# A fused adaLN block on one core: another weight layout, a rearranged last attention tile, and VectorE's order inside each tile

**Trace summary.** One profiled execution on the slowest core, in us unless ns is written; L12 is line 12 of the kernel. 1 busy time (PEld: TensorE's weight loads), 2 busy tenths in 40 slices (PEclk: granted clock), 3 DMA queues, 4 the chain that ended last, 5 costly groups with the idle time before them and its releaser, 6 DMA issues.

```text
span 1398.3 us, 18556 instructions
## 1 busy us (share of the span) xinstructions
PE 1350.7 (97%) x6710; PEld 1103.2 (79%) x6710; DVE 861.4 (62%) x1225; ACT 650.7 (47%) x933; POOL 561.2 (40%) x398
## 2 busy tenths in 40 slices
PE   7899999988889999999999999999999999999998
PEld 5677777766668888888888888788888888888887
DVE  6788888865665555555463655665555555463646
ACT  5577777777553333333333445453333333333411
POOL 1877777743351313323232336561313323232312
PEclk8999999999999999999999999999999999999999
DMA  6322222133411211202020313231211202020102
GB/s 250 122 91 90 90 90 90 60 121 120 143 34 42 68 62 36 82 15 82 15 82 15 112 45 113 76 113 42 72 51 46 82 15 82 15 82 15 67 0 97
DMA packets 91422, 102.43 MB, mean 73 GB/s; under 512 B 68960, under 2 KB 69504, under 8 KB 84864
## 3 DMA queue, kind: packets, MB, share of 16 engines
q1 hardware_dynamic: 91392, 102.05, 22.6%
HBM read 51.69 MB, written 33.57 MB: 61 GB/s over the span
## 4 chain that ended last, share of the span: by engine, by line
PE 79%; DVE 10%; ACT 4%; issue 2%; POOL 2%; DMA 2%; SPq 0%; DVEq 0%; ACTq 0%; POOLq 0%
PE bank L1225 26%; PE bank L1227 25%; PE bank L1226 25%; DVE banks_r L1046 3%; DVE inv_norm L1034 1%; DMA over_x<-xn_bits_scratch 1%; PE bank L1296 1%; ACT up_w_hi L720 1%; POOL up_w_lo L493 1%; DVE ln_raw L868 1%; DVE bank L1004 1%; DVE combT_lo L1015 1%; PE bank L1308 1%; ACT xn L553 1%; DMA x_ring<-in_x_dram 1%
## 5 line engine op out<-in xcount | busy, mean ns | idle before, releaser
L1129 DVE TENSOR_TENSOR h_act<-bank,silu_g 128x512 f32<-128x512 f32 x128 | 88.1, 690 | 407.7 <-PE bank L1227 380.7
L499 POOL TENSOR_TENSOR hs_lo<-h_abs,hs_hi 128x512 fp32r<-128x512 f32 x124 | 170.1, 1401 | 377.7 <-ACT hs_hi L755 377.7
L755 ACT ACTIVATE hs_hi<-h_abs 128x512 fp32r<-128x512 f32 x124 | 72.8, 628 | 325.7 <-DVE h_abs L1170 202.8
L447 POOL TENSOR_TENSOR h_lo<-h_raw,h_hi 128x512 fp32r<-128x512 f32 x64 | 123.2, 1955 | 248.1 <-ACT h_hi L738 248.1
L1225 PE MATMUL bank<-h_hi,up_w_hi 128*128 128x512 f32 x512 | 200.3, 391 | 8.7 <-DVE up_w_lo L1022 6.8
L1225 PE MATMUL bank<-h_hi,gate_w_hi 128*128 128x512 f32 x512 | 201.2, 393 | 4.7 <-POOL h_lo L447 3.1
L1226 PE MATMUL bank<-h_lo,gate_w_hi 128*128 128x512 f32 x512 | 200.2, 391 | 0.0
L1227 PE MATMUL bank<-h_hi,gate_w_lo 128*128 128x512 f32 x512 | 200.0, 391 | 0.0
L1226 PE MATMUL bank<-h_lo,up_w_hi 128*128 128x512 f32 x512 | 199.7, 390 | 0.0
L1227 PE MATMUL bank<-h_hi,up_w_lo 128*128 128x512 f32 x512 | 199.7, 390 | 0.0
L1225 PE MATMUL bank<-down_w_hi,hs_hi 128*128 128x512 f32 x496 | 192.9, 389 | 0.0
(11 more groups left out here) (148 smaller groups left out, 2501.4 us busy)
## 6 DMA issues: line engine op xcount, KB each, us to landing
x_ring<-in_x_dram SPq DMA_DIRECT2D x8, 1024.0 KB, 4.8
x_scratch<-x_ring SPq DMA_DIRECT2D x8, 1024.0 KB, 3.9
xn_bits_scratch<-set_up_stage SPq DMA_DIRECT2D x8, 1024.0 KB, 4.3
over_x<-x_scratch SPq DMA_DIRECT2D x8, 1024.0 KB, 5.0
acc_scratch<-over_x SPq DMA_DIRECT2D x8, 1024.0 KB, 3.9
over_x<-acc_scratch SPq DMA_DIRECT2D x8, 1024.0 KB, 4.9
out_dram<-over_x SPq DMA_DIRECT2D x7, 1024.0 KB, 3.9
w_raw<-in_w_gate_dram SPq DMA_DIRECT2D x4, 1024.0 KB, 5.3
```

What stands on the lines that cost most here:

```text
L447: nc.gpsimd.tensor_tensor(h2_lo[:, k], h2_raw[:, k], h2_hi[:, k].bitcast(F32), ALU.subtract).then_inc(h2_lo_done, 1)
L499: nc.gpsimd.tensor_tensor(hs_lo[:, j], h_abs[:, j], hs_hi[:, j].bitcast(F32), ALU.subtract).then_inc(hs_lo_done, 1)
L755: nc.scalar.activation(hs_hi[:, j], h_abs[:, j], ACT.Copy).then_inc(hs_hi_done, 1)
L1129: nc.vector.tensor_tensor(h_act[:, cc, j], bank[2 * (j % 2) + 1][:], silu_g[:, j % 2], ALU.mult).then_inc(h_done, 1)
```

**Old kernel.**

| what | value |
|---|---|
| median of three runs | 1401.11 us (1399.98 to 1402.62) |
| profiled execution, its own time | 1400.13 us |
| its span in the trace | 1398.3 us |
| TensorE busy | 1350.7 us (97%) |
| VectorE busy | 861.4 us (62%) |
| ScalarE busy | 650.7 us (47%) |
| GpSimd busy | 561.2 us (40%) |
| attention part, loop tile | 36.0 us each |
| stretch of the last attention tile and the first items | 292 to 424 us |

**Task.**

```python
# x: 4 x 1024 x 512 float32, i.e. 8 tiles of 512 tokens
sa, ca, ga, sb, cb, gb = six rows per batch of silu(c) @ wmod   # ga, gb kept away from zero
h = layernorm(x) * (1 + ca) + sa
sigma_q = elu(h @ Wq.T) + 1                       # 16 heads of 32
a = einsum('bhsd,nhde->nbhse', sigma_q, memories) / clip(sigma_q . memory_norms)
combined = sum over the 4 banks n of softmax(bank_weights) * active * a
x = x + ga * (combined @ Wo.T)
h = layernorm(x) * (1 + cb) + sb
g = silu(h @ w_gate) * (h @ w_up)                 # 512 -> 2048
g = the 2 largest of each 4 neighbours by |g|, the others set to 0
out = x + gb * (g @ w_down)
```

**Change tried.** The wrapper reorders the columns of `w_gate` and `w_up` inside each chunk of 512, so that the column of neighbour j and group p stands at j*128+p instead of p*4+j, and the splits read their staging buffer in order. Tile 0 loads and splits the first gate chunk at its end; `gate_w[0]` gets storage of its own, and `mem_raw` shares that of `combined`. In the last tile the first tile's bits load earlier, the joins and `h2_high` are spread over the subtiles, GpSimd makes the low half of blocks 0 and 1 and VectorE that of blocks 2 and 3, and the up chunk is split in subtile 0. The weights of chunk 1 and the second tile's bits are loaded in another order, and two joins of the second tile stand ahead of the second item's silu. In every tile VectorE scales the third subtile ahead of the second norm's statistics, and splits `combT` of the second subtile ahead of gating the first; ScalarE takes the second norm's square root in subtile 2.

```diff
--- before.py
+++ after.py
@@ -76,6 +76,8 @@
 
         w_raw = ctx.enter_context(nc.sbuf_tensor("w_raw", [P, K * CH], F32))
         mods = ctx.enter_context(nc.sbuf_tensor("mods", [P, 4, K, B], F32))
+        gate_w, up_w, down_w = [None] * SLOTS, [None] * SLOTS, [None] * SLOTS
+        gate_w[0] = [ctx.enter_context(nc.sbuf_tensor(f"gate_w0_{half}", [P, K, J, P], F32R)) for half in ("hi", "lo")]
 
 
         with ExitStack() as phase_a:
@@ -110,7 +112,7 @@
             wo_hi = sba("wo_hi", [P, K, D], F32R)
             wo_lo = sba("wo_lo", [P, K, D], F32R)
             ga_all = sba("ga_all", [P, B, D])
-            mem_raw = sba("mem_raw", [P, K, NB, DH])
+            mem_raw = combined[:].rearrange("p k (n e) -> p k n e", n=NB)
 
             xn2 = sba("xn2", [P, S, D])
             set_up_stage = sba("set_up_stage", [P, S, D])
@@ -145,13 +147,12 @@
         def in_halves(name, shape):
             return [sbb(f"{name}_hi", shape, F32R), sbb(f"{name}_lo", shape, F32R)]
 
-        gate_w, up_w, down_w = [None] * SLOTS, [None] * SLOTS, [None] * SLOTS
-        gate_w[0] = in_halves("gate_w0", [P, K, J, P])
         up_w[0] = in_halves("up_w0", [P, K, J, P])
+        gate_w[1] = in_halves("gate_w1", [P, K, J, P])
         h2_raw = sbb("h2_raw", [P, K, T])
-        h2_hi = sbb("h2_hi", [P, K, T], F32R)
         with ExitStack() as first_tile:
             bitsT_first = first_tile.enter_context(nc.sbuf_tensor("bitsT_first", [P, K, 2, T], U16))
+        h2_hi = sbb("h2_hi", [P, K, T], F32R)
         h2_lo = sbb("h2_lo", [P, K, T], F32R)
         silu_g = sbb("silu_g", [P, 2, T])
         over_x1 = sbb("over_x1", [P, 2, S, D])
@@ -169,7 +170,6 @@
         over_x1_rest = over_x1[:, 1]
         gb_row = over_x1_rest[:, 0]
         bitsT = over_x1_rest[:, 1:3].bitcast(U16).rearrange("p k (h n) -> p k h n", h=2)
-        gate_w[1] = in_halves("gate_w1", [P, K, J, P])
         up_w[1] = in_halves("up_w1", [P, K, J, P])
         down_w[0] = in_halves("down_w0", [P, J, D])
         down_w[1] = in_halves("down_w1", [P, J, D])
@@ -230,7 +230,7 @@
             hi, lo = (gate_w, up_w, down_w)[m][c % SLOTS]
             raw = w_stage(c, m)
             if m < 2:
-                raw = raw.rearrange("q k (p j) -> q k j p", j=J)
+                raw = raw.rearrange("q k (j p) -> q k j p", j=J)
             return hi, lo, raw
 
 
@@ -269,7 +269,7 @@
                 sp.dma_start(wq_raw, wqT.rearrange("(k p) n -> p k n", p=P)).then_inc(wq_in, 16)
                 sp.dma_start(bank_sb[:], bank_w.partition_broadcast(P)).then_inc(norm_in, 16)
                 sp.dma_start(norm_raw[:], norm_hd.rearrange("(k p) n -> p k n", p=P)).then_inc(norm_in, 16)
-                sp.dma_start(mem_raw[:], mem_hd.rearrange("(k p) n e -> p k n e", p=P)).then_inc(norm_in, 16)
+                sp.dma_start(mem_raw, mem_hd.rearrange("(k p) n e -> p k n e", p=P)).then_inc(norm_in, 16)
                 load_mod(GA, x_ring[:, place(2)])
                 sp.dma_start(set_up_stage[:], woT.rearrange("(k p) n -> p k n", p=P)).then_inc(wo_in, 16)
                 sp.dma_start(x_ring[:, place(1)], x_t[1]).then_inc(x_in[place(1)], 16)
@@ -289,6 +289,7 @@
                 sp.dma_start(ga_all[:, b], gate_dram[0, b].partition_broadcast(P)).then_inc(ga_in, 16)
             sp.wait_ge(wa_lo, 1)
             load_mod(CB, set_up_stage[:])
+            sp.dma_start(w_stage(0, 0), w_dram(0, 0)).then_inc(w_in[RANK[0, 0]], 16)
 
             def store_x1(t):
                 sp.wait_ge(x1_done, 4 * t + 4)
@@ -310,8 +311,7 @@
             for t in range(1, NT):
                 if t == NT - 1:
 
-                    sp.wait_ge(sigma_done, 4 * NT)
-                    sp.wait_ge(x1_out, 16 * (t - 1))
+                    sp.wait_ge(h1_lo_done, 4 * NT)
                     sp.dma_start(bitsT_first[:].rearrange("p k h n -> p (k h) n"), bits_dram[0],
                                  transpose=True).then_inc(bits_in, 16)
                 store_x1(t - 1)
@@ -320,28 +320,25 @@
                     sp.wait_ge(x1_out, 16 * t)
                     sp.dma_start(x_ring[:, place(t + 2)], x_t[t + 2]).then_inc(x_in[place(t + 2)], 16)
                 if t == 1:
-                    load_w((0, 0))
-                if t == NT - 1:
                     sp.wait_ge(w_lo_dve, 1)
                     load_w((0, 1))
-
+                if t == NT - 1:
                     sp.wait_ge(xn2_done, 4 * t)
                     sp.wait_ge(x1_out, 16 * t)
                     load_w((1, 1))
+                    sp.wait_ge(w_lo_dve, 2)
+                    load_w((1, 0))
                 store_bits(t - 1)
-            sp.wait_ge(w_lo_dve, 2)
-            load_w((1, 0))
             store_x1(NT - 1)
+            sp.wait_ge(xn2_done, 4 * NT)
+            sp.wait_ge(x1_out, 16 * NT)
+            load_bits(1, 0)
             store_bits(NT - 1)
 
 
             sp.wait_ge(w_lo_dve, 3)
             load_w((0, 2))
-            sp.wait_ge(w_lo_pool, 1)
-            load_w((1, 2))
             sp.wait_ge(w_lo_dve, 4)
-            sp.wait_ge(x1_out, 16 * NT)
-            load_bits(1, 0)
 
             def load_y(src, tile):
                 sp.dma_start(y, src[tile]).then_inc(y_in, 16)
@@ -355,6 +352,8 @@
             load_y(x1_t, 0)
             sp.wait_ge(bits_joined, 6)
             load_bits(1, 1)
+            sp.wait_ge(w_lo_pool, 1)
+            load_w((1, 2))
             sp.wait_ge(bits_joined, 8)
             load_bits(2, 0)
             with sp.Fori(1, NT - 2) as t:
@@ -441,8 +440,8 @@
                     nc.gpsimd.tensor_tensor(h1_lo[:, k], h1_full[:, k], h1_hi[:, k].bitcast(F32),
                                             ALU.subtract).then_inc(h1_lo_done, 1)
 
-            def h2_low(t2):
-                for k in range(K):
+            def h2_low(t2, blocks=range(K)):
+                for k in blocks:
                     pool.wait_ge(h2_hi_done, 4 * t2 + k + 1)
                     nc.gpsimd.tensor_tensor(h2_lo[:, k], h2_raw[:, k], h2_hi[:, k].bitcast(F32),
                                             ALU.subtract).then_inc(h2_lo_done, 1)
@@ -463,8 +462,8 @@
                         pool.wait_ge(combT_done, u)
                     nc.gpsimd.tensor_tensor(combined[:].rearrange("p k (b c) -> p (k b) c", c=HALF), r[:, :, 0], r[:, :, 1],
                                             ALU.add).then_inc(comb_done, 1)
-                    if last and s == 1:
-                        h2_low(0)
+                    if last and s < 2:
+                        h2_low(0, (s,))
                     if not last and s in (1, 2):
                         h1_low(t + 1, (2 * s - 2, 2 * s - 1))
                 if not last:
@@ -585,8 +584,12 @@
                 if part != 0:
                     full(2)
                     hi(2)
-                    full(3)
-                    before_last()
+                    if part is None:
+                        full(3)
+                        before_last()
+                    else:
+                        before_last()
+                        full(3)
                     hi(3)
 
             def split_bits(t, blocks):
@@ -680,30 +683,34 @@
                             transposed()
                         else:
                             h1_split(t + 1, before_last=transposed, part=0)
-                        if not first:
-                            ln_sqrt(t - 1, 1)
                     if s == 2:
                         if last:
                             transposed()
                         else:
                             h1_split(t + 1, before_last=transposed, part=None if first else 1)
-                        if not first:
+                        if not first and not last:
+                            ln_sqrt(t - 1, 1)
                             normalize(t - 1, 1, xn2, xn2_done)
                     if s == 3:
-                        if not first:
+                        if not first and not last:
                             split_bits(t - 1, (0, 1))
                         transposed()
+                        if last:
+                            split_bits(t - 1, (0, 1))
 
                     if last and s == 0:
+                        for k in (0, 1):
+                            join_h2(0, 0, k)
+                            h2_high(0, (k,))
+                        split_w(SPLITS[1])
+                    if last and s in (1, 2):
+                        join_h2(0, 0, s + 1)
+                        h2_high(0, (s + 1,))
+                    if last and s == 2:
+                        ln_sqrt(t - 1, 1)
+                        normalize(t - 1, 1, xn2, xn2_done)
+                    if first and s == 3:
                         split_w(SPLITS[0])
-                        join_h2(0, 0, 0)
-                        join_h2(0, 0, 1)
-                    if last and s == 1:
-                        join_h2(0, 0, 2)
-                        join_h2(0, 0, 3)
-                        h2_high(0)
-                    if last and s == 2:
```

(41 more changed lines are left out.)

**Estimate beforehand.** The prediction took TensorE to bound the kernel nearly everywhere. Its terms, 2.5 us in the loop, 17 of idle time and 5 of clock, summed to 24.5 us off 1401.1, giving 1377 us, range 1370 to 1386.

**After the run.** Faster: a run takes 1.7% less time than it did.

| what | before | changed |
|---|---|---|
| median, four runs of each | 1401.29 us | 1377.33 us |
| lowest to highest | 1399.98 to 1402.62 | 1376.97 to 1378.79 |
| span of the profiled execution | 1398.3 us | 1375.7 us |
| TensorE busy in the span | 1350.7 us | 1343.6 us |

The ratio of the times is 0.9831, with a 95% interval of 0.9814 to 0.9848: the kernel is 24.0 us faster.

A forecast was written before the change was run, and what follows sets the result against it.

The forecast's parts named there:

- The stride: Early gate and up splits: the new layout should halve four early pairs, from VectorE's strided 3.84 us against ScalarE's plain 1.90.
- The loop: Six loop tiles: most of a 0.52 us gap per tile, waiting for combT_lo before the second subtile's output product, goes; 2.5 us.
- Nothing was to change in tile 0: Tile 0: nothing added by the new work, as ScalarE and VectorE wait there for the query blocks anyway.
- Idle time and clock around the last tile: Last attention tile and first two gated items: 17 of TensorE's 20.9 us idle go, plus about 5 us of clock.
- 6.8 us for up_w_lo: Last attention tile and first gated items: TensorE's waits for the low half of up weights, 6.8 us, counted among the gaps.
- for silu behind two early joins: Around the last tile and first gated items: one TensorE wait for silu behind the two early joins stays; no size given.
- for hs_lo: First gated item: a TensorE wait for hs_lo stays, since its mask chain on VectorE is untouched; no size given.
- The first pair: Last attention tile: moving the first pair of splits to tile 0 lets the third subtile be scaled about 5 us sooner.
- The second tile's wait: Second tile's gated part: TensorE's 3.1 us wait for h_lo, with that tile's bits loaded ahead of the last weights.

**Why the prediction held, and which of its terms did not.**

**The time.** 1377 us was forecast and 1377.33 measured, against 1401.29 before. The total came out so close partly by luck, because a term that was too large and terms that were left out nearly cancel. The forecast was 24.5 us: 2.5 in the loop, 17 of idle time around the last attention tile and 5 of clock. The two traces show 22.6 us between their spans: 2.9 in the loop, 11.6 of idle time and 4.4 of busy time around the last tile, 1.1 in tile 0 and 2.6 behind the second tile's down product.

**The main cause.** In the last attention tile and the first gated items TensorE waited for other engines, and after the long waits it ran at the lower clock (a granted share of 0.76 in the 6.6 us behind a wait of 3.68 us in the kernel before). From the last tile's start to the second tile's down product the kernel went from 130.82 to 114.78 us, 16.0 of the 22.6 us between the spans. Two things did it in nearly equal parts. With the weight layout alone changed the kernel took 1390.09 us against 1402.16, 11.5 us off by the ratio, because a split of a gate or up chunk fell from 3.8 to 1.9 us on ScalarE and from 3.8 to 2.3 on VectorE. With all new orders but the old layout it took 1391.85 us, 10.7 us off. In the stretch around the last tile itself the layout alone takes 7.4 and the orders alone 7.9 of the 16.0 us, though 1.8 of these 7.9 lie where the clock happened not to fall. The largest single piece is the layout's: the wait of 5.39 us for the second item's up weights went with the layout alone and was back with the orders alone, and the way from the second item's gate product to it took 8.27 us with the old layout and 2.92 with the new one, to 0.01 us, in every kernel that was run.

**The stride.** The prediction had the new layout halve the early splits. It set VectorE's 3.84 us for a strided split beside ScalarE's 1.90 us for a plain one, two different engines. ScalarE did halve, 3.87 to 1.91 us in the medians of its up splits; VectorE fell to 0.6 of its time (3.82 to 2.27 us for the first up chunk), so there the step was too large, and GpSimd's splits of 512 columns of an up chunk fell from 1.57 to 1.30 us. The Trainium skill says in "SBUF — State Buffer", section "Door 1: The DMA port swizzle", that consecutive accesses inside one 16-byte line run at full bandwidth and that "each access that crosses to a new line pays a penalty". The old layout read one float32 in every 16 bytes, and the traces agree with a penalty for it; how large it is depends on the engine. The Trainium skill gives in "ScalarE: Activation LUTs", section "What ACT_TABLE_LOAD costs", 186 ns + 0.833 ns per element for an activation with immediate scale and bias, from which an estimate for 2048 elements is 1.89 us; the 1.90 us of the plain split agree, and the strided one took twice that.

**The loop.** The prediction took most of a 0.52 us gap per tile, the wait for combT_lo ahead of the second subtile's output product, 2.5 us in all. The six loop tiles lost 2.86 us, and with the loop's order alone in the kernel before they took 212.55 us against 215.36. The size of this term was right, and the gap went. But TensorE's waits for combT_lo in the loop fell by 3.1 us (4.4 to 1.3), 1.5 us of waits for sigma came new, and the remaining 1.3 us are shorter busy time (210.97 to 209.68 us), which the prediction had not counted. Nothing was to change in tile 0; the trace has 1.1 us less there, but tile 0 took 75.03 to 76.18 us in kernels that differ in the last tile alone, so that is not ascribed.

**Idle time and clock around the last tile.** This is the term that was mis-sized. 17 of 20.9 us of idle time were to go from the start of the last attention tile to the second tile's down product; 11.6 went. The lower clock was to give back 5 us; TensorE's busy time for the same matmuls fell by 4.4. The waits that the prediction named, 6.8 us for up_w_lo and 3.1 for h_lo, went, but it saw only one of the waits that took their place. One of those it named, for silu behind two early joins, is there with 1.98 us. One it named, for hs_lo, does not show. One of 2.8 us ahead of the first gated product was not foreseen: VectorE's last scaling stands behind the norm's scalars, and these behind ScalarE's square root, which comes only after the last join and 1.28 us of table load. A silu wait of 2.66 us in the second tile, behind the copies that end the second item's mask chain, was not foreseen either, where before there were 1.18 us.

**The first pair.** The prediction gave the move of the first gate chunk's two splits to tile 0 as the reason why the third subtile is scaled about 5 us sooner. It is scaled 4.3 us sooner, 12.7 instead of 17.0 us after the tile's start, but the step from there to a gain failed. With the pair put back into the last tile the third subtile came 1.9 us later, the first gated product 0.7 us later, and the kernel took 1377.3 us, the same time. With VectorE's old order of the statistics in the last tile it came 2.4 us later and the first gated product not at all later (23.59 us against 23.58 after the tile's start). Both together were not put back.

**What the last tile did hang on.** It was, for the part that could be shown, ScalarE's program. In the kernel before, ScalarE reached the second norm's square root in subtile 1 and stood idle for its variance, with two joins, four copies and combT behind it. The timeline of the kernel before:

```profile
308.64 0.21 ACT L559 ACTIVATE ln_sd<-ln_var 128x4 f32<-128x4 f32 x1 [5.50 <-DVE ln_var L876]
...
313.05 2.19 ACT L738 ACTIVATE h_hi<-h_raw 128x512 fp32r<-128x512 f32 x4
315.15 0.57 ACT L634 ACTIVATE combT_hi<-bank 128x512 fp32r<-128x512 f32 x1
...
316.50 0.79 PE L1225 MATMUL bank<-wo_hi,combT_hi 128*128 128x512 f32 x1 [3.68 <-DVE combT_lo L1015]
```

The same places in the changed kernel, ScalarE's chain and what ends it:

```profile
303.31 0.60 ACT L637 ACTIVATE combT_hi<-bank 128x512 fp32r<-128x512 f32 x1 [1.50 <-PE bank L1323]
...
306.07 0.63 ACT L745 ACTIVATE h_hi<-h_raw 128x512 fp32r<-128x512 f32 x1
306.72 1.28 ACT L558 ACT_TABLE_LOAD   x1
308.01 0.20 ACT L558 ACTIVATE ln_sd<-ln_var 128x4 f32<-128x4 f32 x1
308.25 0.18 DVE L891 RECIPROCAL ln_rstd<-ln_sd 128x4 f32<-128x4 f32 x1 [2.29 <-ACT ln_sd L558]
...
311.11 0.50 PE L1240 MATMUL bank<-h_hi,gate_w_hi 128*128 128x512 f32 x1 [2.83 <-DVE banks_r L1055]
```

With the square root put back ahead of the joins, the wait for combT_lo was back with 4.49 us, the last tile took 27.88 instead of 23.58 us, and the kernel took 1380.03 us. Net of the 1.8 us that the first item gave back, this is 2.5 of the 7.8 us that last tile and first item together lost (61.02 to 53.20). The layout alone takes 3.1 of them, so all new orders on top of it take 4.7. The rest, a little over 2 us, may be the spreading of the copies between the joins and the sharing of the low halves between GpSimd and VectorE; no run tried that alone, and it stays open. With the old layout all new orders together take only 2.6 us of these two stretches, so the two halves of the change help each other there.

**The second tile's wait.** The prediction had the wait of 3.1 us for h_lo go with the earlier bits. The way from the first down product to the second tile's gate product went from 14.16 to 10.88 us in every kernel with the new order of loads and joins, with either layout, and not with the layout alone (15.69). That it belongs to the new orders is shown; which of them it is was not tried alone. The earlier load of the bits is what the traces point to. In the kernel before, ScalarE stood idle for these bits twice ahead of the joins that h_lo is made from:

```profile
379.54 1.38 ACT L728 ACTIVATE h_raw<-over_x 128x1024 uint16<-128x1024 uint16 x1 [1.13 <-DMA over_x<-xn_bits_scratch]
...
388.20 1.37 ACT L728 ACTIVATE h_raw<-over_x 128x1024 uint16<-128x1024 uint16 x1 [2.32 <-DMA over_x<-xn_bits_scratch]
```

In the changed kernel its joins of the second tile wait for no transfer.

**What was left out.** Behind the second tile's down product 2.6 us more went. TensorE's only long wait there was 2.0 us for GpSimd's up_w_lo as the second pass's weights are split; it is gone with the layout alone (973.35 us to the end, against 975.97) and is back with the old layout under the new orders (977.25 us). The prediction's sum had nothing for it.

**What to carry to other kernels.**

An engine that waits in its program for a small result holds up all that stands behind it, and what it holds up can matter more than its busy time: ScalarE was 47% busy, and one square root placed ahead of two joins made the last tile and the first item 2.5 us longer. Before a move is credited with a gain, look which engine the next consumer really waits for; work taken off VectorE, off the limiting chain, gave nothing that the time shows here. A reordering of constants outside the kernel, so that the copies on chip read in order, took half of ScalarE's split and 0.4 of VectorE's, and it helps wherever those copies bound a wait, also far from where one looks: 2.6 us of it came in the second pass's weights.

**What the runs showed of the hardware that was not expected.**

**The table load had no drain beside it.** In the changed kernel ScalarE's copy ends at 306.70 us, the table load runs from 306.72 for 1.28 us, and the square root starts at 308.01. The Trainium skill gives in "ScalarE: Activation LUTs", section "What ACT_TABLE_LOAD costs", about 1283 ns for the load and about 1380 ns of drain. The first figure agrees, and the second does not show between these instructions; the measurement decides.

**The same wait does not always cost the clock.** After a silu wait of 2.66 us part of the changed kernel's matmuls ran at the lower level, with a granted share of 0.86 in the stretch behind it. In the kernel with the square root put back ahead of the joins the same wait of 2.66 us, ahead of the same matmuls, left the clock at full speed, though TensorE was busy 11.05 of the 13.71 us before the matmul at full clock in both. The two waits (timelines), then the two stretches (view of stretches), the changed kernel first:

```profile
389.68 0.50 PE L1240 MATMUL bank<-h_hi,gate_w_hi 128*128 128x512 f32 x1 [2.66 <-ACT silu_g L777]
```

```profile
393.32 0.50 PE L1241 MATMUL bank<-h_hi,gate_w_hi 128*128 128x512 f32 x1 [2.66 <-ACT silu_g L778]
```

```profile
389.68:402.31 12.63, 12.63 (x48) 10.26 (x49) 1.95 (x3) 7.43 (x10) 2.41 (x2) 0.86 0.20 43
```

```profile
393.32:404.33 11.01, 11.01 (x49) 9.11 (x49) 1.96 (x3) 7.34 (x10) 2.43 (x2) 1.00 0.22 49
```

The same work took 12.63 and 11.01 us: 1.6 us hang on whether a wait of this length makes the clock fall, and differences of this size between two single traces should not be put down to an edit without a look at the clock.
